# A transformer decoder layer on one core: more unused TensorE products at the start, and another order of the same work

## The diff under test

The seven unused products become thirteen: seven before the first LayerNorm turn (the two transposes of a tile), three before the second, three before the third; each of these turns comes behind its products. The play-through gets other assumed load times, counts only a share of the duration of some TensorE stages as activity (PE_STREAMED), uses 0.39 in place of 0.385 as its busy share, and all the tables of weights are replaced, so that the order on every engine may differ. The banks get helper functions that return the same numbers as before. Which engine does which stage, and the instructions of each stage, stay.

```diff
-WARM = 7
+WARM = (7, 3, 3)
...
-        add("turn", (n, t), "pe", 0.22, [("norm", (n, t))] + ([("warm", ())] if n == LN1 and t == 0 else []), [ln_bank(n, t)], last)
+        add("turn", (n, t), "pe", 0.22, [("norm", (n, t))] + ([("warm", (t,))] if n == LN1 and t < len(WARM) else []), [ln_bank(n, t)], last)
...
-    loads = (("load_x", (0,), 2.1), ("load_x", (1,), 0.6), ("load_v", (), 0.5), ("load_x", (2,), 0.8),
-             ("load_x", (3,), 1.0), ("load_biases", (), 0.1), ("load_qk", (), 2.2), ("load_x", (HALF,), 0.5),
+    loads = (("load_x", (0,), 2.1), ("load_x", (1,), 0.6), ("load_v", (), 0.5), ("load_x", (2,), 1.9),
+             ("load_x", (3,), 0.1), ("load_biases", (), 0.1), ("load_qk", (), 2.0), ("load_x", (HALF,), 0.5),
...
-    add("warm", (), "pe", 1.49, [("load_x", (0,))])
+    for i in range(len(WARM)):
+        add("warm", (i,), "pe", 0.22 * WARM[i], [("turn", (LN1, i - 1))] if i else [("load_x", (0,))])
...
-PE_BUSY = 0.385
+PE_BUSY = 0.39
+PE_STREAMED = {"pv": 0.75, "prob_T": 0.87, "attn_turn": 0.76, "x_scores": 0.66, "x_read": 0.85, "spread": 0.67, "down": 0.76,
+               "out_proj": 0.92, "scale_T": 0.85}
...
 URGENCY = {
-    "attn_turn": 354, "quant": 142, "normalise": 100, "pv": 59, "binade": 55, "prob_T": 49, "x_table": 48,
...
+    "split": 158, "quant": 142, "pv": 85, "centre": 51, "load_o": 50, "max": 49, "load_qk": 48, "exp": 42,
...
 PATIENCE = {
-    "act": 0.34, "pe": 0.12, "dve": 0.1, "pool": 0.0,
+    "pool": 1.14, "pe": 0.14, "dve": 0.08, "act": 0.0,
 }
...
-            pe_used[window] = pe_used.get(window, 0.0) + here
+            pe_used[window] = pe_used.get(window, 0.0) + here * PE_STREAMED.get(key[0], 1.0)
...
-                pe_used[window + 1] = us - here
+                pe_used[window + 1] = (us - here) * PE_STREAMED.get(key[0], 1.0)
...
                 if stage == "warm":
-                    for i in range(WARM):
+                    for i in range(WARM[at[0]]):
                         pe.matmul(bank[7][:, 0:P], ident, ident, start=True, stop=True)
...
+PROB_BANKS = (2, 3)
+UP_BANKS = ((0, 1), (0, 1), (0, 1), (0, 1))
+DOWN_BANKS = (2, 3, 2, 3)
+def prob_bank(u):
+    return PROB_BANKS[u % len(PROB_BANKS)]
+def up_bank(i):
+    banks = UP_BANKS[i // FC]
+    return banks[i % len(banks)]
+def down_bank(g):
+    return DOWN_BANKS[g]
```

More of the change, by code:

```diff
@@ L147, in stages @@
         add("exp", (u,), "act", 0.53, [("centre", (u,))])
-        add("prob_T", (u,), "pe", 0.49, [("exp", (u,))], [2 + u % 2], ("prob_copy", (u,)))
+        add("prob_T", (u,), "pe", 0.49, [("exp", (u,))], [prob_bank(u)], ("prob_copy", (u,)))
         add("prob_copy", (u,), "act", 0.5, [("prob_T", (u,))] + ([("pv", (u - 2,))] if u >= 2 else []))
@@ L202, in stages @@
             lows = [("low", (t,)) for t in tiles]
-            add("up", (i,), "pe", 0.37, lows + [("q_out", (UP, 1))], [i % 2], ("gelu", (i,)))
+            add("up", (i,), "pe", 0.37, lows + [("q_out", (UP, 1))], [up_bank(i)], ("gelu", (i,)))
             reused = [("split", (i - GELU_RING,))] if i >= GELU_RING else keys[1, 0] + keys[1, 1]
@@ L208, in stages @@
             add("split", (i,), "dve", 0.35, [("round", (i,))] + reused)
-            banks = [2 + g % 2] if f == 0 else []
+            banks = [down_bank(g)] if f == 0 else []
             add("down", (i,), "pe", 0.56, [("split", (i,)), ("q_out", (DOWN, 1))], banks, ("final", (tiles[-1],)))
@@ new lines @@
+    "split": 158, "quant": 142, "pv": 85, "centre": 51, "load_o": 50, "max": 49, "load_qk": 48, "exp": 42,
+    "low": 39, "warm": 39, "x_max": 36, "turn_copy": 36, "attn_turn": 35, "q_copy": 35, "x_exp": 35,
+    "prob_copy": 33, "final": 33, "binade": 31, "k_rest": 30, "normalise": 29, "add": 29, "x_prob_T": 29,
+    "out_proj": 22, "load_up": 21, "x_mask": 21, "v_even": 21, "stats": 19, "v_odd": 18, "k_copy": 17,
+    "v_own": 16, "v2_zero2": 15, "v2_zero": 14, "load_rows": 14, "q_divide": 14, "scores": 11, "reload": 11,
@@ new lines @@
+    "v_move": 11, "x_table": 11, "v_copy": 9, "v_spread": 9, "load_ctx": 9, "x1": 8, "load_blocks": 8,
+    "round": 8, "norm": 8, "load_vo": 6, "q_clip": 4, "load_v": 3, "amax": 2, "x_scores": -1, "k": -2,
+    "rows_copy": -2, "x2": -4, "q_add": -5, "x_scale": -10, "store": -10, "q_inverse": -12, "add_down": -12,
+    "x_read": -12, "load_row_biases": -13, "q_exponent": -15, "turn": -17, "load_biases": -18, "spread": -19,
+    "down": -21, "v": -21, "spread_copy": -21, "load_x": -22, "scale_T": -24, "valid": -24, "k_flat": -27,
@@ L244 @@
+    "qk_bias": -28, "x_prob_copy": -33, "q_round": -35, "add_bo": -37, "load_weights": -40, "up": -40,
+    "q_cut": -43, "scale_copy": -43, "attn_copy": -45, "x_fill": -45, "rstd": -45, "load_alibi": -54,
+    "q_out": -55, "q_step": -63, "prob_T": -64, "q": -65, "load_mask": -76, "gelu": -152,
 }
 DRIFT = {
-    "v2_zero": 48.0, "k_copy": 26.4, "x1": 21.6, "spread": 20.4, "add_bo": 14.8, "x_prob_T": 14.4,
-    "v_copy": 12.0, "k_flat": 12.0, "v_odd": 12.0, "q_add": 11.2, "turn": 9.5, "scale_T": 8.6, "reload": 8.0,
@@ L250 @@
[L250 to L254, removed]
@@ L255 @@
-    "x_prob_copy": -14.8, "q_cut": -19.2, "v_move": -24.0, "q_divide": -24.0, "scale_copy": -34.0,
-    "q_out": -36.8, "q_inverse": -140.8,
+    "q_exponent": 72.0, "x_max": 50.8, "v2_zero": 48.0, "q_round": 48.0, "x_prob_T": 30.4, "q_cut": 24.0,
+    "scale_copy": 21.3, "q": 19.2, "v_copy": 12.0, "x1": 12.0, "final": 10.0, "q_inverse": 8.0, "x_mask": 6.4,
+    "out_proj": 6.0, "store": 5.2, "reload": 4.8, "x_read": 4.8, "k": 4.0, "k_rest": 3.2, "v_spread": 3.2,
+    "load_x": 2.7, "gelu": 2.4, "q_out": 2.4, "v_even": 1.6, "normalise": 1.4, "prob_copy": 1.4, "spread": 1.2,
@@ new lines @@
+    "x2": 0.8, "add_bo": 0.8, "stats": 0.7, "turn_copy": 0.4, "x_scale": 0.4, "pv": 0.4, "norm": 0.3, "up": 0.2,
+    "centre": -0.4, "attn_turn": -0.4, "turn": -0.6, "x_prob_copy": -0.8, "attn_copy": -1.0, "down": -1.2,
+    "round": -1.5, "k_copy": -1.6, "warm": -2.1, "exp": -3.0, "scores": -4.0, "x_scores": -4.8, "max": -5.0,
+    "prob_T": -7.0, "amax": -8.8, "k_flat": -10.4, "q_copy": -13.6, "x_exp": -15.2, "q_add": -20.8,
+    "v_move": -24.0, "v": -29.6, "scale_T": -33.0, "q_step": -84.8,
@@ L698, in _ @@
                         act.wait_ge(pv_ready, u - 1)
-                    act.activation(p_T[:, u % 2, :, :], bank[2 + u % 2][:, :].rearrange("p (g q) -> p g q", g=4),
+                    act.activation(p_T[:, u % 2, :, :], bank[prob_bank(u)][:, :].rearrange("p (g q) -> p g q", g=4),
                                    ACT.Copy).then_inc(probs_copied, 1)
@@ L751, in _ @@
                         act.wait_ge(split_ready, i - GELU_RING + 1)
-                    act.activation(h_sb[:, i % GELU_RING, :], bank[i % 2][:, 0:GN], ACT.Gelu_apprx_tanh,
+                    act.activation(h_sb[:, i % GELU_RING, :], bank[up_bank(i)][:, 0:GN], ACT.Gelu_apprx_tanh,
                                    bias=bias_cols[:, BUP + f:BUP + f + 1], scale=1.0 / ACT_SCALE).then_inc(gelu_ready, 1)
@@ L963, in _ @@
                     dve.wait_ge(b_down_added, t + 1)
-                    dve.tensor_tensor(x_sb[:, t, :], bank[2 + g % 2][:, (t % GT) * E:(t % GT + 1) * E],
+                    dve.tensor_tensor(x_sb[:, t, :], bank[down_bank(g)][:, (t % GT) * E:(t % GT + 1) * E],
                                       x_sb[:, t, :], ALU.add).then_inc(final_ready, 1)
@@ L1039, in _ @@
                     pe.wait_ge(exp_ready, u + 1)
-                    dst = claim(2 + u % 2, (probs_copied, u + 1))
+                    dst = claim(prob_bank(u), (probs_copied, u + 1))
                     for g in range(4):
@@ L1126, in _ @@
                     pe.wait_ge(xn_low_ready, GT * (g + 1))
-                    dst = claim(i % 2, (gelu_ready, i + 1))
+                    dst = claim(up_bank(i), (gelu_ready, i + 1))
                     k = 0
@@ L1142, in _ @@
                     if f == 0:
-                        claim(2 + g % 2, (final_ready, GT * (g + 1)))
+                        claim(down_bank(g), (final_ready, GT * (g + 1)))
                     for t in range(GT):
-                        dst = bank[2 + g % 2][:, t * E:(t + 1) * E]
+                        dst = bank[down_bank(g)][:, t * E:(t + 1) * E]
                         for part, src in enumerate((h_hi, h_lo)):
```

## The program it belongs to

```
x = x + self_attn(layernorm(x))      # q, k, v, o: 256x256; scores/sqrt(16), causal, alibi, softmax, @ v
x = x + cross_attn(layernorm(x))     # softmax(x @ ctx.T / 16, masked) @ ctx
q_up, s_up = quantize_to_mxfp4(W_up);  q_dn, s_dn = quantize_to_mxfp4(W_down)
x = x + gelu(layernorm(x) @ (q_up*s_up) + b_up) @ (q_dn*s_dn) + b_down
```

## Baseline

| | before |
|---|---|
| time, median of 2 runs | 136.56 us (136.06 to 137.05) |
| time of the profiled execution | 137.14 us |
| span of the profile | 135.4 us |
| PE busy | 120.1 us (89%) |
| PEld busy | 87.4 us (65%) |
| DVE busy | 108.6 us (80%) |
| ACT busy | 84.2 us (62%) |
| POOL busy | 75.2 us (56%) |
| mean granted TensorE clock | 0.962 |

### Profiler output for the unedited kernel

The page is one execution under the profiler, slowest core; times in us unless marked ns, Lnnn a source line. Parts: engine busy times, 40 slices in busy tenths (PEclk is TensorE's granted clock), DMA queues, the critical chain, the costliest instruction groups (busy, mean ns, idle before and its releaser), DMA issues. The chain is left out here.

```text
span 135.4 us, 3237 instructions
## 1 busy us (share of the span) xinstructions
PE 120.1 (89%) x1060; PEld 87.4 (65%) x1060; DVE 108.6 (80%) x253; ACT 84.2 (62%) x180; POOL 75.2 (56%) x140
## 2 busy tenths in 40 slices
PE   0959999999999999979999999747998989999990
PEld 0847447744657785667786666534556778999990
DVE  5582995899998799988989999969977696864632
ACT  2130479259788768947877787647568588545520
POOL 7854400237959634754670767882645979544330
PEclk9995999999999999999999999995599999999999
DMA  4999607999400000000000000000000002020112
GB/s 124 265 362 391 234 2 252 363 354 371 82 5 5 0 5 0 5 0 0 0 7 0 0 5 0 0 0 2 5 0 0 0 0 85 0 78 0 48 34 78
DMA packets 8879, 10.69 MB, mean 79 GB/s; under 512 B 1664, under 2 KB 7936, under 8 KB 8736
## 3 DMA queue, kind: packets, MB, share of 16 engines
q1 hardware_dynamic: 7776, 9.64, 21.3%
q10 hardware_dynamic: 1088, 0.86, 2.0%
HBM read 9.45 MB, written 1.05 MB: 78 GB/s over the span
## 5 line engine op out<-in xcount | busy, mean ns | idle before, releaser
L623 POOL TENSOR_TENSOR s_sb<-s_sb,s_max 128x512 f32<-128x512 f32 x16 | 16.8, 1049 | 25.2 <-DVE s_max L837 25.2
L957 DVE TENSOR_TENSOR h_lo<-h_sb,h_hi 128x256 fp32r<-128x256 f32 x32 | 15.7, 497 | 8.3 <-POOL h_hi L612 8.3
L1132 PE MATMUL bank<-xn_T,w_up_q 128*128 128x256 f16 x128 | 20.6, 296 | 1.2 <-DVE w_down_q L947 0.6
L753 ACT ACTIVATE h_sb<-bank,bias_cols 128x256 f32<-128x256 f32 x32 | 14.9, 473 | 10.4 <-PE bank L1132 8.9
L612 POOL CAST h_hi<-h_sb 128x256 fp32r<-128x256 f32 x32 | 14.1, 448 | 12.1 <-ACT h_sb L753 12.1
L1148 PE MATMUL bank<-w_down_q,h_hi 128*128 128x256 f32 x64 | 18.6, 317 | 0.0
L585 POOL TENSOR_TENSOR rstd<-var_eps,minus_half 128x1 f32<-128x1 f32 x24 | 16.0, 665 | 2.0
L1148 PE MATMUL bank<-w_down_q,h_lo 128*128 128x256 f32 x64 | 16.3, 281 | 0.0
L581 POOL TENSOR_SCALAR var_eps<-mean_var 128x1 f32<-128x1 f32 x24 | 8.0, 331 | 13.8 <-DVE mean_var L786 12.9
L653 ACT ACTIVATE xn_T<-bank 128x256 f32<-128x256 f32 x16 | 6.1, 382 | 15.2 <-PE bank L990 15.1
L1003 PE MATMUL bank<-xn_T,w_T 128*128 128x512 f32 x32 | 14.6, 600 | 0.5 <-issue 0.5
(11 more groups left out here) (88 smaller groups left out, 261.4 us busy)
## 6 DMA issues: line engine op xcount, KB each, us to landing
raw_T<-in_W_up_T_dram SPq DMA_DIRECT2D x1, 1024.0 KB, 8.7
raw<-in_W_up_dram SPq DMA_DIRECT2D x1, 1024.0 KB, 11.5
raw_T<-in_W_down_T_dram SPq DMA_DIRECT2D x1, 1024.0 KB, 5.4
raw<-in_W_down_dram SPq DMA_DIRECT2D x1, 1024.0 KB, 8.0
ctx_T<-in_ctx_by_feature_dram SPq DMA_DIRECT2D x1, 1024.0 KB, 10.1
ctx_sb<-in_ctx_dram SPq DMA_DIRECT2D x1, 1024.0 KB, 12.8
out_dram<-x_sb SPq DMA_DIRECT2D x8, 128.0 KB, 1.7
x_sb<-in_x_dram SPq DMA_DIRECT2D x4, 128.0 KB, 3.5
```

The lines of the kernel that those rows point to most:

```text
L623: pool.tensor_tensor(tile, tile, s_max[:, u % S_RING, :].unsqueeze(2).broadcast_to([P, HC, S]), ALU.subtract).then_inc(centred, 1)
L753: act.activation(h_sb[:, i % GELU_RING, :], bank[i % 2][:, 0:GN], ACT.Gelu_apprx_tanh, bias=bias_cols[:, BUP + f:BUP + f + 1], scale=1.0 / ...
L957: dve.tensor_tensor(h_lo[:, i % H_RING, :], h_sb[:, i % GELU_RING, :], h_hi[:, i % H_RING, :].bitcast(F32), ALU.subtract).then_inc(split_r ...
L1132: last = pe.matmul(dst[:, 0:GN], w_up_q[:, c, f * P:(f + 1) * P], xn_T16[:, g * GT:(g + 1) * GT, at16:at16 + P], start=(k == 0), stop=(k = ...
```

## Timing with the edit

Run time went up by 2.4%.

| | before | after |
|---|---|---|
| time, median | 136.57 us (10 runs, 134.95 to 138.96) | 139.86 us (11 runs, 137.52 to 140.68) |
| time of the profiled execution | 137.14 us | 139.7 us |
| span of the profile | 135.4 us | 137.9 us |
| PE busy | 120.1 us | 121.6 us |
| mean granted TensorE clock | 0.962 | 0.959 |

The change made the kernel slower: the ratio is 1.0237, with a 95% interval from 1.0131 to 1.0343, which leaves open whether it is slower by more than 2%. Measured again later, it was 1.037 (1.029 to 1.045). Executions over 1.5% above the fastest of the same kernel are left out of these ratios but not of the medians.

What follows compares the result with a forecast made beforehand. TensorE was taken to bound the kernel; 0.7 us at the start, 1.3 us from the second clock fall and 0.3 us of other idle time made 2.3 us off, giving 134.2 us, between 131.2 and 137.6 us.

Steps and rivals of the forecast that it cites:

- TensorE bounds the kernel: Whole kernel: TensorE is busy nearly throughout, so an order can win only its idle time and its time at halved clock.
- The start gains 0.7 us: Start: queries' and keys' products begin about 0.4 us sooner, and turns of tiles 2 and 3 give some 0.3 us.
- The six products were put at 2.75 us: Start: six added unused products at 0.46 us each; gaps take up to 1.5 us of their 2.75 us, 1.25 us remains.
- two turns said to have run at half clock before: Start: the turns of tiles 2 and 3, run at half clock before, were to give some 0.3 us.
- Half of the 2.6 us of the late fall of the clock, 1.3 us: Between 90 and 100 us: full clock would cut 7.68 us of TensorE work to 5.0 us; half that prize was counted.
- 0.3 us of other idle time: TensorE idle time beyond the start and the second clock fall: 0.3 us was counted as won.
- A new order can spread that work: Near 90 to 100 us: reordering can spread VectorE's quantising of the down weights, but may open a gap elsewhere.
- The other side: Reordered middle opens gaps, half clock in two more slices, first queries 1.2 us later: about 140 us; slower by over 2%: 0.10.
- VectorE's quantisation keeps TensorE waiting ahead of the late fall: Ahead of the clock fall near 91 to 98 us: TensorE idled because VectorE, quantising the down weights, kept it waiting.

## Looking back

### Why the prediction was wrong

The main cause of the slower time is one step of the new order on GpSimd: the addition of the down bias to tile 3 comes ahead of the LayerNorm 2 steps of tile 6. TensorE waited 2.56 us for that tile and then ran at half clock for two slices of the profile. With that addition alone moved behind those steps the changed kernel took 135.36 us (135.0 to 135.89); with it in place the change takes 139.86 us, or 139.18 us when measured again. Without the six added products the same move brought the new order from 139.29 to 135.78 us, measured on two chips. That is level with the kernel before (ratio 1.0005, 0.9952 to 1.0057), beside which the change stood at 1.037 on the same chip. From the "up" products just ahead of the gap to the last product, the move took off 3.95 us: 2.27 us are the clock, which filling the gaps with unused products gave back too, and 1.68 us the gap itself.

- **TensorE bounds the kernel, and an order can win only its idle time and its halved clock.** This held, in the other direction: the trace after the change has 1.43 us more busy time on TensorE and 1.07 us more idle time, together the 2.5 us by which the span grew.
- **The start gains 0.7 us.** The traces agree, the times do not show it. The added products brought the later landmark, those "up" products, forward by 0.8 to 0.9 us in two pairs of traces. But the new order took 139.29 us without them and 139.18 us with them, and in the order of before they changed the median from 137.46 to 137.21 us, within the spread. The terms under the 0.7 us were loose. The six products were put at 2.75 us, from the 0.46 us that each of the first seven took, mostly at half pace; they took 1.66 us after the change, but 2.48 us (1.49 + 0.99) with the addition on GpSimd moved and nothing at the start altered. And of the two turns said to have run at half clock before, the trace shows one, tile 3's with 0.69 us for its two transposes; the four before it took 0.76 us together.
- **Half of the 2.6 us of the late fall of the clock, 1.3 us, and 0.3 us of other idle time come off.** This is the step that failed. In place of a gain of 1.6 us, the wait on GpSimd and the clock behind it cost 3.95 us against the same order with the addition moved. The late pair of slices at half clock stayed, the slice saved at the start came back near 80 us, and the idle time grew. "A new order can spread that work" was a hope and not a reading of rows: nothing in the rows of before says where another order puts its gaps. Nor was the prize one of every execution. In 21 further runs of the kernel before, on two chips, the mean clock was 0.974 in two, 0.987 or 0.988 in sixteen and 1.00 in three, never the 0.962 of the profile that the 2.6 us were read from.
- **The other side: new gaps in the reordered middle, about 140 us.** The time was met, and the gaps were the mechanism, in part. But the clock was not lost in two more slices: it was half in three before and in three after. And the queries were not delayed by 1.2 us; they began 1.5 us sooner. A chance of 0.10 for slower was too low for a change that draws a whole new order.
- **What the order's model missed.** The stage list gives an addition of the down bias 0.7 us; this one took 1.69 us, most of it while VectorE subtracted one bf16 tensor of 2048 columns from another. GpSimd's power operation took 1.11 us in place of 0.57, and the shift 0.86 in place of 0.26, in the same stretch. The Trainium skill, page "GPSIMD Engine Reference", section 1 "Specifications", says that GpSimd's SBUF interfaces are shared with VectorE and that the two contend when a VectorE instruction reads two SBUF inputs or runs in a two-port mode. The trace agrees, with 1.69 against 0.73 us, but no run took VectorE's work away to show it by itself. With the addition moved it took 0.72 us, but then the power operation beside the same subtraction took 1.49 us. Which of the replaced tables put the addition first was not tried.
- **VectorE's quantisation keeps TensorE waiting ahead of the late fall.** This reading of the kernel before holds for part of the gaps. The longer one, 1.58 us, goes back to GpSimd, as the new gap does: ScalarE waited 1.10 us for the shift, and its next copy and VectorE's xn_T came late behind that. Only the gap of 0.78 us lies at VectorE alone, which ran a step of the quantisation (L930) ahead of the xn_T that TensorE needed.

```profile
89.81 0.60 ACT L642 ACTIVATE xn<-x_sb,shift,rstd 128x256 f32<-128x256 f32 x1 [1.10 <-POOL shift L589]
...
90.71 0.42 DVE L800 SCALAR_TENSOR_TENSOR xn_T<-bank,xn_T 128x256 f16<-128x256 f32 x1 [1.19 <-ACT xn_T L650]
...
91.28 0.41 PE L990 MATMUL bank<-const,xn 128*128 128x128 f32 x2 [1.58 <-DVE xn_T L800]
...
91.79 1.23 DVE L930 TENSOR_TENSOR q_x<-q_x,q_big 128x2048 bf16<-128x2048 bf16 x1
...
93.50 0.45 PE L1090 MATMUL bank<-const,xs_sb 128*128 128x128 f32 x1 [0.78 <-DVE xn_T L800]
```

Open is whether the new order, freed of that one step, is better than the old. With the added products its four runs took 135.0 to 135.89 us, inside the 134.44 to 138.3 us of the kernel before on that chip; without them it is level by the ratio of 1.0005.

### What to carry to other kernels

When TensorE starves for a few microseconds, follow the wait back through every engine to the one that had a choice: here an operation that nobody needed soon stood ahead of a short chain that all waited for, on an engine that was idle nearly half the time. A gap on TensorE can be paid twice, by its length and by the clock behind it. Filling it with unused products gave back only the second part here, 2.27 of 3.95 us, and so priced the two apart. A new order from a search is a new draw of gaps: forecast it with a wide range on both sides, unless the order itself can be read. And what a gap or a fall of the clock costs is to be read from several executions before a prize is counted on it.

### What the runs showed of the hardware

The granted clock of the profile reads 1.00 in the first microseconds, yet the first seven products took 3.35 us, 0.48 each, and the later ones 0.28 each at the same reading. In the new order without the added products, with the addition on GpSimd moved, the first v products took 3.68 us in place of 1.97, also at a reading of 1.00. So the profile's clock does not show the half pace at the start; the durations do. The Trainium skill, page "TensorE: Matmul & The Clock Gate", Part 1, puts it that "the default state is throttled, and activity releases the throttle", and that the moment of release varies from run to run. The traces agree: behind the same seven products and the same turn, three more took 0.83 us in two executions of the changed kernel, 1.19 us in the kernel with filled gaps and 1.49 us in the one with the moved addition, whose orders differ from it only much later.

The same gap does not always cost the clock. From 75 to 80 us TensorE was busy 3.72 us in the changed kernel and fell to half clock near 79 us. In the kernel with the moved addition it was busy 3.68 us in the same stretch, by the same order up to there, and kept the full clock:

```profile
75.00:80.00 5.00, 3.68 (x46) 2.72 (x46) 4.93 (x11) 3.27 (x8) 4.24 (x8) 1.00 0.01 3
80.00:85.00 5.00, 4.83 (x46) 3.57 (x44) 4.90 (x12) 4.41 (x11) 3.38 (x5) 1.00 0.00 0
```
